# A seven-stage network kernel: the order of TensorE's work in the front, variances as products of two rounded parts, wider out-projection, one table load less

**Trace summary.** One profiled execution on the slowest core, in us unless ns is written; L12 is line 12 of the kernel. 1 busy time (PEld: TensorE's weight loads), 2 busy tenths in 40 slices (PEclk: granted clock), 3 DMA queues, 4 the chain that ended last, 5 costly groups with the idle time before them and its releaser, 6 DMA issues. The chain is left out here.

```text
span 1687.5 us, 28702 instructions
## 1 busy us (share of the span) xinstructions
PE 1423.5 (84%) x9388; PEld 763.8 (45%) x9388; DVE 978.3 (58%) x2922; ACT 837.4 (50%) x1372; POOL 319.5 (19%) x322
## 2 busy tenths in 40 slices
PE   2554445979997979996889986999989989999999
PEld 1211113943335934442455554566556643434343
DVE  4231111168885178885677764899735546666665
ACT  1232222147763157775788883666533324444443
POOL 7777770000000000001100002233155400000000
PEclk8755656989998989997799997999989979999999
DMA  3888875200000200002000000111100000000000
GB/s 72 49 75 53 56 52 33 88 24 1 1 1 24 85 1 1 2 1 78 1 2 2 2 2 10 46 48 47 50 1 0 0 1 19 20 25 19 25 19 32
DMA packets 61342, 45.16 MB, mean 27 GB/s; under 512 B 10042, under 2 KB 54211, under 8 KB 61112
## 3 DMA queue, kind: packets, MB, share of 16 engines
q1 hardware_dynamic: 54840, 37.25, 12.8%
q0 software_dynamic: 6400, 6.57, 5.2%
HBM read 21.96 MB, written 6.81 MB: 17 GB/s over the span
## 5 line engine op out<-in xcount | busy, mean ns | idle before, releaser
L493 POOL DMA_INDIRECT e_rows<-in_item_emb_dram,e_ids x200 | 189.0, 945 | 63.3 <-issue 60.3
L812 ACT ACTIVATE f_g<-f_pf,gelu_b 128x400 f32<-128x400 f32 x256 | 139.1, 601 | 18.2 <-PE f_pf L756 16.1
L674 PE MATMUL c_po<-region,toep 100*100 (+3 forms) x1024 | 121.9, 281 | 18.4 <-PEq L449 7.9
L1625 ACT ACTIVATE x_hm<-x_pf,x_b 128x512 f32<-128x512 f32 x100 | 68.7, 687 | 120.2 <-PE x_pf L1551 119.5
L674 PEld LDWEIGHTS c_po<-region,toep 100*100 100x100 f32 (+1 forms) x1024 | 118.5, 177 | 21.8 <-issue 21.6
L541 PE MATMUL e_pz<-ident,e_rows 128*128 128x128 f32 x100 | 26.4, 415 | 115.7 <-DMA e_rows<-in_item_emb_dram,e_ids 115.7
L1679 DVE TENSOR_SCALAR x_hm<-x_pf,x_b 128x512 f32<-128x512 f32 x100 | 75.1, 751 | 75.2 <-PE x_pf L1551 70.2
L756 PE MATMUL f_pf<-f_z,d1c 64*64 64x400 f32 x1024 | 118.5, 536 | 0.0
L858 DVE BATCH_NORM_STATS2 f_stats<-conv_out 100x6 f32<-100x64 f32 x512 | 108.6, 220 | 0.0
L970 POOL TENSOR_TENSOR a_wbase<-a_wbase,ident 128x128 f32<-128x128 f32 x2 | 1.5, 764 | 544.5 <-DMA a_wbase<-in_r_base_dram 544.5
L1551 PE MATMUL x_pf<-x_xn,x_w1c 64*128 64x512 f32 x400 | 101.2, 625 | 0.0
(11 more groups left out here) (252 smaller groups left out, 3158.2 us busy)
## 6 DMA issues: line engine op xcount, KB each, us to landing
toep<-lag_kernels SPq DMA_DIRECT2D x32, 314.1 KB
region<-e_x SPq DMA_DIRECT2D x100, 64.0 KB, 7.8
out_dram<-x_outs SPq DMA_DIRECT2D x25, 256.0 KB, 2.0
r_wa<-expert_w SPq DMA_DIRECT2D x64, 64.5 KB, 1.8
r_wb<-expert_w SPq DMA_DIRECT2D x64, 64.5 KB, 1.8
e_rows<-in_item_emb_dram,e_ids POOLq DMA_INDIRECT x200
expert_w<-in_r_w_dram SPq DMA_DIRECT2D x1, 2193.0 KB, 7.8
e_dft<-in_dft_dram SPq DMA_DIRECT2D x1, 315.6 KB
```

Of the source, the lines that this page charges most:

```text
L493: pool.indirect_dma_start(rows[:, t % SLOTS, q * HID:(q + 1) * HID], None, D["item_emb"], bass.IndirectOffsetOnAxis(ap=ids[:, token:token ...
L674: mm = pe.matmul(po[k][bank][0:NJ, (2 * po_par + ch) * NB:(2 * po_par + ch + 1) * NB], toep[0:rows, k, 2 * bank + ch, a:a + SEQ - 1:2], G. ...
L812: act.activation(g[:, n % 2, 2 * ck + par, :], pf[2 * ck + par][:, 0:COLS], ACT.Gelu, bias=G.gelu_b[:, layer, ck:ck + 1]).then_inc(gelu_do ...
L1625: act.activation(hm[:, 0, ck, :], pf[0][ck % 2][:, :], ACT.Relu, bias=b1[:, ck:ck + 1]).then_inc(relu0, 1)
```

**Old kernel.**

| | before |
|---|---|
| time, median of 3 runs | 1691.32 us (1690.0 to 1693.63) |
| the profiled execution's own time | 1689.31 us |
| its span | 1687.5 us, mean granted clock 0.895 |
| PE busy | 1423.5 us (84%) |
| DVE busy | 978.3 us (58%) |
| ACT busy | 837.4 us (50%) |
| POOL busy | 319.5 us (19%) |

**Task.**

```python
def ref(x):                                    # x: (128, 200) token ids
    h = ln(item_emb[x] + pos_emb)
    for l in range(2):                         # "front": conv and FFN
        y = irfft(rfft(h, axis=1) * cw[l])     # a long convolution per channel
        h = ln(y + h)
        h = ln(gelu(h @ d1[l] + b1[l]) @ d2[l] + b2[l] + h)
    h = h + attention(layernorm(h))            # tanh phases, cos/sin scores, causal
    z = relu(layernorm(h) @ Wi.T + bi)         # routed stage, 16 experts per sequence
    for l in range(2):
        z = relu(z @ Ws[l].T + bs[l] + z @ Wr[l, e].T + br[l, e] + z)
    h = h + z @ Wo.T + bo
    h = h + ssm(layernorm(h))                  # state-space stage: linear recurrence
    h = h + experts(layernorm(h))              # 32 experts per token by argmax
    return h
```

**Patch.**

- Embedding: centering and variance of tile t move from step t+1 to step t, on PE and DVE.
- FFN: PE's and ACT's orders in a step change, and the up-projection and GELU of tile s move from step s+1 to step s, both halves together at the end of the step.
- Attention: the table load at the head of a step is issued in step 0 alone.
- Routed and state-space stages: ACT squares twice, once in float32 and once rounded to float32r; POOL (routed) or DVE (state space) subtracts the two, and two float32r products on PE take the place of the float32 one. In the routed stage the variance and the Ln/Exp move later in the step, the centered tile has two banks, and the out-projection has two products of 400 columns for four of 200.

```diff
+def act_square_high(act, Q, L, n, bank=0):
+
+    act.wait_ge(L.centered_ready, n + 1)
+    at_least(act, L.variance_ready, n)
+    act.activation(L.square[:, :], L.centered_banks[bank][:, 0:L.cols], ACT.Square).then_inc(L.square_ready, 1)
+    act.activation(Q.parts[:, 0, :], L.centered_banks[bank][:, 0:L.cols], ACT.Square).then_inc(Q.high_ready, 1)
+
+
+def square_low(eng, Q, L, n):
+
+    eng.wait_ge(L.square_ready, n + 1)
+    eng.wait_ge(Q.high_ready, n + 1)
+    at_least(eng, L.variance_ready, n)
+    eng.tensor_tensor(Q.parts[:, 1, :], L.square[:, :], Q.parts[:, 0, :], ALU.subtract).then_inc(Q.low_ready, 1)
+
+
+def pe_variance_parts(pe, G, Q, L, n):
+
+    pe.wait_ge(Q.high_ready, n + 1)
+    pe.wait_ge(Q.low_ready, n + 1)
+    at_least(pe, L.log_ready, n)
+    pe.matmul(L.variance[:, 0:L.cols], G.mean_r[:], Q.parts[:, 0, :], start=True, stop=False)
+    pe.matmul(L.variance[:, 0:L.cols], G.mean_r[:], Q.parts[:, 1, :], start=False, stop=True).then_inc(L.variance_ready, 1)
...
@@ phase_embed, PE and DVE @@
-                    m = t - 1
+                    m = t
...
-                run_unrolled(pe, NT, 1, step)
+                run_unrolled(pe, NT, 0, step)
@@ phase_ffn, PE then ACT @@
                 def step(s, k):
-                    m, d, b, o = s - 1, s - 2, s - 3, s - 5
+                    d, b, o = s - 2, s - 3, s - 5
                     if exists(s, NT):
                         pe.wait_ge(scaled_ready, s + 1)
                         at_least(pe, z_ready, s)
...
                             mm = pe.transpose(pz[:, q * NJ:(q + 1) * NJ], scaled[:, k, q * PC:(q + 1) * PC],
                                               G.flip[:])
                         mm.then_inc(z_turned, 1)
-                    if exists(m, NT):
-                        pe.wait_ge(z_ready, m + 1)
-                        up(m, 0)
+                    if exists(b, NT):
+                        pe.wait_ge(c2_ready, b + 1)
+                        at_least(pe, back_done, b - 1)
+                        for q in range(SEQ_TILE):
+                            mm = pe.transpose(pback[1 - k][0:NJ, q * PC:(q + 1) * PC],
+                                              c2[:, 1 - k, q * NJ:(q + 1) * NJ], G.ident[:])
+                        mm.then_inc(back_turned, 1)
                     if exists(d, NT):
                         at_least(pe, c2_ready, d)
                         pe.matmul(pv[:, 0:COLS], G.keep[:, layer, :], z[:, d % 3, :], start=True, stop=False,
                                   skip_group_check=True)
-                        pe.wait_ge(gelu_done, 4 * d + 4)
-                        for ck in range(2):
-                            for par in range(2):
-                                mm = pe.matmul(pv[quad(par), 0:COLS], G.d2c[:, layer, ck, :],
-                                               g[:, k, 2 * ck + par, :], start=False, stop=(ck == 1),
-                                               skip_group_check=True)
-                        mm.then_inc(down_made, 1)
                     if last and exists(o, NT):
                         pe.wait_ge(back_done, o + 1)
                         at_least(pe, z_ready, min(s + 1, NT))
...
                             mm = pe.transpose(pz[:, q * NJ:(q + 1) * NJ], back_rows[:, 1 - k, q * PC:(q + 1) * PC],
                                               G.ident[0:NJ, 0:NJ])
                         mm.then_inc(out_turned, 1)
-                    if exists(m, NT):
-                        up(m, 1)
-                    if exists(b, NT):
-                        pe.wait_ge(c2_ready, b + 1)
-                        at_least(pe, back_done, b - 1)
-                        for q in range(SEQ_TILE):
-                            mm = pe.transpose(pback[1 - k][0:NJ, q * PC:(q + 1) * PC],
-                                              c2[:, 1 - k, q * NJ:(q + 1) * NJ], G.ident[:])
-                        mm.then_inc(back_turned, 1)
+                    if exists(d, NT):
+                        pe.wait_ge(gelu_done, 4 * d + 4)
+                        for ck in range(2):
+                            for par in range(2):
+                                mm = pe.matmul(pv[quad(par), 0:COLS], G.d2c[:, layer, ck, :],
+                                               g[:, k, 2 * ck + par, :], start=False, stop=(ck == 1),
+                                               skip_group_check=True)
+                        mm.then_inc(down_made, 1)
+                    if exists(s, NT):
+                        pe.wait_ge(z_ready, s + 1)
+                        up(s, 0)
+                        up(s, 1)
                 run_unrolled(pe, NT, 5 if last else 3, step)
 
             @block.scalar
...
                                        bias=G.gelu_b[:, layer, ck:ck + 1]).then_inc(gelu_done, 1)
 
                 def step(s, k):
-                    m, d, b, o = s - 1, s - 2, s - 3, s - 5
+                    d, b, o = s - 2, s - 3, s - 5
                     if exists(s, NT):
                         act.wait_ge(z_turned, s + 1)
                         at_least(act, down_made, s - 2)
                         act.activation(z[:, s % 3, :], pz[:, 0:COLS], ACT.Identity).then_inc(z_ready, 1)
-                    if exists(m, NT):
-                        gelu(m, 0)
+                    if exists(b, NT):
+                        act.wait_ge(back_turned, b + 1)
+                        at_least(act, back_done, b - 1)
+                        act.activation(square[:, 1 - k, :], pback[1 - k][0:NJ, :], ACT.Square).then_inc(square_ready, 1)
+                    if last and exists(o, NT):
+                        act.wait_ge(out_turned, o + 1)
+                        act.activation(G.t_flat[:, o * COLS:(o + 1) * COLS], pz[:, 0:COLS], ACT.Identity,
+                                       bias=G.vec[:, 8 + layer:9 + layer],
+                                       scale=G.out_scale[:, layer:layer + 1]).then_inc(out_ready, 1)
                     if exists(d, NT):
                         act.wait_ge(down_made, d + 1)
                         at_least(act, back_turned, d - 1)
                         act.activation(c2[:, k, :], pv[:, 0:COLS], ACT.Identity,
                                        bias=G.d2bc[:, layer:layer + 1]).then_inc(c2_ready, 1)
-                    if last and exists(o, NT):
-                        act.wait_ge(out_turned, o + 1)
-                        act.activation(G.t_flat[:, o * COLS:(o + 1) * COLS], pz[:, 0:COLS], ACT.Identity,
-                                       bias=G.vec[:, 8 + layer:9 + layer],
-                                       scale=G.out_scale[:, layer:layer + 1]).then_inc(out_ready, 1)
-                    if exists(m, NT):
-                        gelu(m, 1)
-                    if exists(b, NT):
-                        act.wait_ge(back_turned, b + 1)
-                        at_least(act, back_done, b - 1)
-                        act.activation(square[:, 1 - k, :], pback[1 - k][0:NJ, :], ACT.Square).then_inc(square_ready, 1)
+                    if exists(s, NT):
+                        gelu(s, 0)
+                        gelu(s, 1)
...
@@ phase_attention, ACT @@
                     has_n, has_m = exists(n, NT), exists(m, NT)
-                    act.preload_act_table_set("silu_and_others")
+                    if i == 0:
+                        act.preload_act_table_set("silu_and_others")
...
@@ phase_routed, then phase_ssm @@
-        L = Norm(ctx, nc, sem, "r", COLS, 1e-5)
+        L = Norm(ctx, nc, sem, "r", COLS, 1e-5, banks=2)
+        Q = SquareParts(ctx, nc, sem, "r", COLS)
         wi, wo, vec = (tile for tile, _ in G.routed_weights)
         S = StreamParts(ctx, nc, sem, "r", COLS)
         wih, wil = sb("wih", [128, LH], F32R), sb("wil", [128, LH], F32R)
...
             @block.gpsimd
             def _(pool):
                 def step(t, k):
-                    pool_split_stream(pool, S, L, t, k, G.t[:, ds(t * SEQ_TILE, SEQ_TILE), :], NJ)
-                run_steps(pool, NT, 0, step)
+                    n, q = t, t - 1
+                    if exists(n, NT):
+                        pool_split_stream(pool, S, L, n, k, G.t[:, ds(n * SEQ_TILE, SEQ_TILE), :], NJ)
+                    if exists(q, NT):
+                        square_low(pool, Q, L, q)
+                run_steps(pool, NT, 1, step)
 
             @block.tensor
             def _(pe):
...
                     if exists(i, NT):
                         pe.wait_ge(low_ready, 2 * i + 2)
                         at_least(pe, b_done, 2 * (t - 4))
+                        at_least(pe, in_done, 2 * i)
                         for par in range(2):
                             pe.matmul(pm[par][:, 0:COLS], wih[:], xs[:, k, par, :], start=True, stop=False)
                             pe.matmul(pm[par][:, 0:COLS], wil[:], xs[:, k, par, :], start=False,
...
                             pe.matmul(pm[2 + g][:, 0:COLS].rearrange("p (o c) -> p o c", o=2), wa[:, 1 - k, g, 0:LH],
```

(47 more changed lines are left out.)

**Predicted.** Each stage was taken to have its own limit, so the terms were summed by stages: -4.5, -13, +6, 0, -9 and +4 give -16.5 us, hence 1674 us, 8 times in 10 between 1655 and 1689 us.

**Effect.** New time over old: 0.983, so faster.

The changed kernel takes 1663.2 us (median of 4 runs, 1660.58 to 1664.68), the kernel before took 1691.84 us beside it: a ratio of 0.983, 95% interval 0.981 to 0.985, so about 28.6 us less. The profiled execution has a span of 1658.6 us for 1687.5, 28.9 us less.

A forecast was written before the change was run, and what follows sets the result against it.

The forecast's parts named there:

- Embedding: Embedding's last tile: its centering no longer waits for the product of the tile before; -4.5 us.
- Attention: Attention stage: the dropped load of 1.28 us ended 0.84 us before PE's product that ACT needed; 0.
- FFN 0: First FFN layer, PE's stream: three form changes for six, fewer DVE waits, about 0.4 us a tile; -13 us.
- FFN 1: Second FFN layer: out transposes wait for ACT's copy behind four GELUs, 5.5 us for about 5.3; +6 us.
- Routed stage: Routed stage: PE loses some 0.7 us of 5.45 a tile, the DVE's 5.0 bind, 5.15 with waits; -9 us.
- State space: State-space stage: second square and DVE subtraction take up to 2.3 us, shorter product gives 0.4 back; +4 us.

**Why the prediction was right, and where its steps missed.**

The forecast was 1674 us, 16.5 us less by its sum; the kernel takes 1663.2 us, about 28.6 us less, inside the range of 1655 to 1689. The direction was right and so was the stage that would give most; the sum was too small because the gains of FFN 0 and FFN 1 were sized too low, by 6.7 and 8.6 us, and the 9 us counted on in the routed stage, which did not come, hid part of that. That the time lies as far inside the range as it does is in part the luck of these opposite misses.

The main cause of the gain is the new order of PE's and ACT's work in the FFN's step. With that order alone put into the kernel before, it took 1671.0 us for 1690.2, about two thirds of the gain, and FFN 0 fell from 179.4 to 159.6 us, exactly as in the whole change. Two things in it are shown separately. First, the back transposes came to the head of the step, which broke a ring of waits: back transposes on PE, square on ACT, reduction and scaling on the DVE, next step on PE. With those transposes alone moved ahead, FFN 0 took 171.2 us, 8.2 less, at 4.96 us a step for 5.12. Second, the array changes its form (the rows by columns of it that a product uses) three times in a step and not five. With the rest of the order, which does this, the step went from 4.96 to 4.61 us and the stage lost another 11.5 us. A small product put between the two halves of the up-projection cost 0.09 us in their own form and 0.52 us in another: 0.21 us for each change. The 0.35 us that the step lost with two changes fewer make 0.17 each.

Step by step:

- Embedding, forecast -4.5 us: measured -6.2 us. The mechanism is as forecast: the last tile no longer queues behind the norm of the tile before, and is centered at 259.22 us for 264.54, though its rows came no earlier. The start of the convolution after it also wanders by some 3 us between profiles (282.7 to 286.3 us in three kernels with the old order, 276.5 to 279.5 in four with the new one).
- FFN 0, forecast -13 us from fewer changes of form and fewer waits: measured -19.7 us. The causes were right. The mis-sized term is the gain of a step: 0.40 us was counted on, from 5.07 to 4.67 us, and 0.51 came, from 5.12 to 4.61. The stage's end, which the forecast left out, is 4 us shorter too (from the last tile's first transposes to the next stage 18.9 us for 23.2). A little is paid back in convolution 1, which took 69.2 to 70.1 us in the five kernels with the new order and 68.1 and 68.6 in the two others; why was not followed up. The forecast also spoke of six changes of form in FFN 0 before; there were five, as the two groups of transposes share one.
- FFN 1, forecast +6 us from a new ring: PE's out transposes write the bank of the tile's first transposes and wait until ACT has copied it, and that copy stands behind four GELUs of the tile before. Measured -2.6 us. The ring is there: with the copy moved between the two GELU halves the step fell from 5.47 to 4.95 us, and the kernel took 1649.9 us for 1693.2 of the kernel before. The forecast gave the ring 5.5 us, though its terms add up to 5.6. What failed is the size of the old step: it was taken as 5.3 us from a count of ACT's instructions in a window, and was 5.44 us by the starts in the timeline. So the ring cost almost nothing against before; it ate what the fewer changes of form would have given, some 16 us. The 2.6 us come from the stage's end, which the forecast left out here too: 21.5 us after the last tile's first transposes for 25.8.
- Attention, forecast 0: measured -1.1 us, which is no change: the stage took 243.1 to 246.2 us in the three kernels with the load and 244.0 to 246.8 in the four without. The dropped load of 1.28 us gave way to waiting: ACT now idles 2.15 us before the same activation, where load and wait made 2.12 us.
- Routed stage, forecast -9 us because PE would have 0.7 us less to do in a step and the DVE's 5.0 us would bind: measured -0.6 us, which is no change: the old stage alone took 195.0 to 198.2 us in three profiles. The step in the later part of the stage went from 5.47 to 5.53 us. Both terms failed. PE had hardly less to do: the two float32r products of the variance took 0.77 us from their start to that of the out-projection, the one float32 product 0.68 us to its next, and the out-projection in two products of 400 columns 0.82 us for 0.83. The DVE's work grew: with POOL's new pass its casts took 737 ns in the mean for 363, and it was busy 38.34 of 40 us for 36.85, some 5.3 us of a step and not 5.0. With POOL's pass left out the stage took 190.5 us, so that pass costs 7 us there, most of them in its first six steps; behind these the step was still 5.42 us, as PE was then busy 119.0 of 120 us. So without POOL's pass, too, the stage would not have given the 9 us. The Trainium skill, GPSIMD Engine Reference under Specifications, says that GpSimd shares its SBUF interfaces with VectorE, and that instructions of VectorE in a 2-port performance mode or with two SBUF inputs contend with it. The trace agrees for two SBUF inputs: the DVE's subtractions of two SBUF tiles took 570 ns beside an idle POOL and, in the changed kernel, 724 to 1336 ns where they met its work, while the sum of the out-projection and the stream, which reads a PSUM bank, kept its 634 ns. The casts behave likewise, 363 ns and 690 to 1250 ns; whether they run in a 2-port mode no run here shows.
- State space, forecast +4 us: measured +1.0 us. The mis-sized term is the second square and the subtraction, for which up to 2.3 us were allowed: they took 0.59 and 0.69 us, and PE's first product of the variance starts 1.97 us after the first square for 1.65. So PE waits 0.23 us, and the shorter products pay for most of it: 4.98 us a step for 4.93.

**What to carry to other kernels.**

Order an engine's step so that products of one array form stand together, and put what starts another engine's long chain at the step's head; both were worth more here than any shorter product. When work of two tiles shares a bank or a queue, write down the whole ring, the copies and what stands ahead of them, before a step is called free. Before work is moved to an engine with time to spare, look at what runs beside it at that moment. Take the length of the old step from starts in the timeline, not from counts in a window.

**What the runs showed of the hardware.**

- A change of the array's form cost PE 0.17 to 0.21 us among float32 products: 0.43 us for two changes added by a small product, 0.35 us for two saved by the new order.
- Two float32r products of 400 columns between float32 ones took 0.77 us to the next start, though four of them in a row start every 0.18 us (1107.60, 1107.78, 1107.96 and 1108.15 us). A part of that was waiting for ACT (0.26 us ahead of the next weight load); the rest was not isolated.
- Some DVE work was far slower beside POOL work: a cast of 64x400 to float32r took 363 ns beside an idle POOL and up to 1250 ns beside a busy one, a subtraction of that size from SBUF 570 and up to 1336 ns. The sum of the out-projection and the stream, which reads a PSUM bank, took 634 ns either way.
